# Global attention core: exponentials over three banks instead of two, values one triple later, a ring of eighteen probability blocks

**Profile.** How to read it: one execution, slowest core, us unless ns; L and a number is a source line. 1 busy time by engine, 2 the same in 40 slices (tenths; PEclk the granted TensorE clock), 3 DMA queues, 4 the chain that set the end, 5 groups by cost and what they waited for, 6 DMA issues and landing times.

```text
span 821.3 us, 12080 instructions
## 1 busy us (share of the span) xinstructions
PE 621.0 (76%) x4620; PEld 350.7 (43%) x4620; DVE 522.7 (64%) x968; ACT 414.3 (50%) x576; POOL 157.6 (19%) x147
## 2 busy tenths in 40 slices
PE   3936995865999999695899989934779947038991
PEld 1423774454787877222222222201423315037770
DVE  7999999589687767668453455135834566104775
ACT  2361110343577776735899989933546615103330
POOL 5710010339001000303000000002210000542654
PEclk9977997958899999867799999976979977559996
DMA  5004300200000000604610000000264100161530
GB/s 180 0 1 58 105 4 3 116 0 1 0 1 2 1 0 1 250 1 153 204 54 1 14 23 17 1 26 0 77 209 125 54 26 0 58 200 53 178 110 32
DMA packets 32425, 48.01 MB, mean 58 GB/s; under 512 B 13479, under 2 KB 18537, under 8 KB 31561
## 3 DMA queue, kind: packets, MB, share of 16 engines
q1 hardware_dynamic: 28737, 36.35, 14.0%
q0 software_dynamic: 3632, 10.90, 4.0%
HBM read 34.70 MB, written 10.34 MB: 55 GB/s over the span
## 4 chain that ended last, share of the span: by engine, by line
PE 47%; DVE 29%; ACT 7%; issue 7%; DMA 4%; POOL 3%; SPq 3%; POOLq 0%; ACTq 0%; DVEq 0%
PE banks L1312 7%; PE banks L1293 6%; PE banks L237 4%; ACT work L1345 4%; PE banks L238 4%; PE banks L239 4%; PE banks L1475 4%; DVE work L309 3%; PE banks L1485 3%; PE banks L1289 2%; DVE work L308 2%; PE banks L822 2%; POOL x_sorted L1564 2%; SPq L1094 1%; PE banks L279 1%
## 5 line engine op out<-in xcount | busy, mean ns | idle before, releaser
L1345 ACT ACTIVATE work<-banks 128x1024 f32<-128x1024 f32 (+2 forms) x192 | 173.4, 952 | 35.7 <-PE banks L1293 34.4
L1293 PE MATMUL banks<-half 32*128 32x512 f32 (+2 forms) x384 | 89.5, 490 | 14.6 <-POOL half L1038 6.7
L1312 PE MATMUL banks<-work,arena 128*32 128x512 f32 (+2 forms) x768 | 97.2, 579 | 2.6 <-DVE work L1382 2.1
L1293 PEld LDWEIGHTS banks<-half 32*128 32x128 f32 x384 | 35.7, 186 | 110.9 <-ACT work L1345 83.5
L1382 DVE TENSOR_TENSOR work<-work,cst 128x1024 f32<-128x1024 f32 x32 | 38.2, 1223 | 65.5 <-ACT work L1345 65.5
L899 ACT ACTIVATE arena<-banks,w_m_b 128x512 f32<-128x512 f32 x80 | 55.2, 690 | 44.9 <-PE banks L239 44.9
L237 PE MATMUL banks<-half 128*128 128x512 f32 x160 | 67.3, 421 | 4.0 <-ACT half L903 2.0
L238 PE MATMUL banks<-half 128*128 128x512 f32 x160 | 65.0, 406 | 0.0
L239 PE MATMUL banks<-half 128*128 128x512 f32 x160 | 64.8, 405 | 0.0
L960 DVE TENSOR_TENSOR arena<-arena,banks 128x512 f32<-128x512 f32 x64 | 44.0, 688 | 25.7 <-ACT arena L899 24.3
L883 DVE TENSOR_TENSOR half<-arena,half 128x512 fp32r<-128x512 f32 x74 | 52.8, 719 | 3.6 <-ACT half L909 2.2
(11 more groups left out here) (265 smaller groups left out, 1225.7 us busy)
## 6 DMA issues: line engine op xcount, KB each, us to landing
half<-q_parts SPq DMA_DIRECT2D x32, 256.0 KB, 3.9
q_parts<-half SPq DMA_DIRECT2D x16, 256.0 KB, 4.0
arena<-arena SPq DMA_DIRECT2D x64, 64.0 KB, 2.1
arena<-in_rope SPq DMA_DIRECT2D x2, 1536.0 KB, 8.5
half<-k_parts SPq DMA_DIRECT2D x16, 128.0 KB, 3.0
x_sorted<-in_empty SPq DMA_DIRECT2D x1, 1950.0 KB, 14.3
arena<-x_sorted SPq DMA_DIRECT2D x15, 130.0 KB, 3.8
w_m_w<-in_m_w SPq DMA_DIRECT2D x1, 1280.0 KB
```

Source lines behind the costliest of these rows:

```text
L1293: ins = pe.matmul(bank[kv][:, 0:4 * w].rearrange("p (h q) -> p h q", h=4), k_rows[n][r, b, k0:k0 + 128], q_rows[r, b, :, q0:q0 + w], start ...
L1312: ins = pe.matmul(bank[4 + o % 2][32 * kv:32 * kv + 32, 0:4 * w], vt[n][:, tile, kv, :], p[:, kv % 2 * CH:kv % 2 * CH + 4 * w], start=(kt ...
L1345: act.activation(p, two[hp][:, :, 0:4 * w], ACT.Exp, scale=HD ** -0.5).then_inc(exp_done, 1)
```

**Starting point.**

- median of 3 runs: 821.27 us (820.28 to 823.19)
- the profiled execution's own time, and its span: 823.19 us, 821.3 us
- PE (TensorE matmul) busy: 621.0 us, 76%
- PEld (TensorE weight load) busy: 350.7 us, 43%
- DVE (VectorE) busy: 522.7 us, 64%
- ACT (ScalarE) busy: 414.3 us, 50%
- POOL (GpSimd) busy: 157.6 us, 19%
- the global core, first exponential's start to last one's end: 390.4 to 537.6 us
- granted TensorE clock, 389.5 to 400 us, and 400 to 540 us: 0.52, and 1.00 of full speed

**Computes.**

```python
def sdpa(q, k, v, mask):
    scores = jnp.einsum('bhqd,bhkd->bhqk', q, k) / np.sqrt(HD).astype(np.float32)
    scores = jnp.where(mask, scores, jnp.float32(-1e+30))
    probs = jax.nn.softmax(scores, axis=-1)
    return jnp.einsum('bhqk,bhkd->bhqd', probs, v)
...
x = x + global_latent_attn(rmsnorm(x, norm1_w), g_wq, g_kv_down, g_k_up, g_v_up, g_wo)
x = x + local_gqa_attn(rmsnorm(x, norm2_w), l_wq, l_wk, l_wv, l_wo)
```

**Patch.** The global core gets programs of its own for TensorE and ScalarE. The 288 blocks of scores (72 units x 4 heads) are taken in 96 triples: TensorE fills banks 0 to 2 and banks 3 to 5 in turn, and ScalarE takes one exponential of 1536 columns over three banks. The exponentials go to a ring of 18 blocks (six triples; six blocks of it lie where the first rope table was). The values of a unit are computed once the triple after the one with its last block has its exponential done and the scores after that are issued. Sums of values now lie in banks 6 and 7, and the output projection uses whichever of the two has just been copied out; its place, and that of the addition to X, is 14 units behind the end for the second chunk and 10 for the others. The local core keeps its pairs and its order.

```diff
--- before.py
+++ after.py
@@ -186,8 +186,8 @@
         wts = {name: sb("w_" + name, list(dram[name].shape)) for name in dram
                if name.split("_")[0] in ("r1", "m1", "norm", "g", "l", "r2", "ids", "first")
                and name != "m1_w2"}
-        two = [stack.enter_context(nc.psum_tensor(f"banks{i}", [128, 2, CH], f32)) for i in range(4)]
-        bank = [two[i // 2][:, i % 2, :] for i in range(8)]
+        banks = stack.enter_context(nc.psum_tensor("banks", [128, 8, CH], f32))
+        bank = [banks[:, i, :] for i in range(8)]
         eps = sb("eps", [128, 3])
         ssm_bias = sb("ssm_bias", [128, MH])
         norm_w = sb("half_norm_w", [128, 2])[:, :]
@@ -972,6 +972,7 @@
         vt = [place(A0, B * NQT, KVH, 32), place(A0 + 2048, B * NLT * 2, KVH, 32)]
         A0 += 2048 + 128 * B * NLT * 2
         rope = [place(A0 + 3072 * n, 2, L + CH) for n in range(2)]
+        ring_end = place(A0, 6 * CH)
         A0 = -(-(A0 + 6144) // 8) * 8
         part_halves = [[place_half(A0 + CH * (2 * n + a), CH) for a in range(2)] for n in range(3)]
         A0 += 6 * CH
@@ -1071,7 +1072,7 @@
             def fetch_q(c):
 
                 if n == 1 and c == 0:
-                    sp.wait_ge(scores_ready, 2 * UG)
+                    sp.wait_ge(scores_ready, NTR)
                 for g in range(4):
                     there = q_dram[n][g % 2, :, tok(c)].rearrange("(h r) t -> r h t", h=4)
                     sp.dma_start(q_raw[g::4, c // 2, :, c % 2 * CH:c % 2 * CH + CH], there).then_inc(q_in[c], 16)
@@ -1241,6 +1242,7 @@
 
         UG, UL = len(units(0)), len(units(1))
         base_u, base_o = (0, UG), (0, len(tiles(0)))
+        NTR = 4 * UG // 3
         per_chunk = (NQT // 2, NLT)
 
         def span_of(n, o):
@@ -1261,11 +1263,101 @@
 
             return {u: o // per_chunk[n] for u, o in ends(n).items() if (o + 1) % per_chunk[n] == 0}
 
-        D_VALUES, D_COPY, D_NORM, D_OUT, D_SUM = 1, 2, 5, 9, 10
-
-        def pe_core(pe, n):
+        D_VALUES, D_COPY, D_NORM, D_SUM = 1, 2, 5, 10
+
+        def d_sum(n, c):
+
+            return 14 if (n, c) == (0, 1) else D_SUM
+
+        def triple_of(s):
+
+            return s // 3
+
+        def out_bank(c):
+
+            u = {c: u for u, c in chunk_ends(0).items()}[c] + d_sum(0, c) - 1
+            return (units(0)[u][0] if u < UG else len(tiles(0))) - 1
+
+        wo_after = [out_bank(c) for c in range(NCH)]
+
+        def ring(s, n):
+
+            s %= 18
+            return work[:, CH * s:CH * (s + n)] if s < 12 else ring_end[:, CH * (s - 12):CH * (s - 12 + n)]
+
+        def pe_global(pe):
+            U, TL, done_at = units(0), tiles(0), {}
+            for u, c in chunk_ends(0).items():
+                done_at[u + d_sum(0, c) - 1] = c
+
+            def scores(m):
+                if m == 0:
+                    pe.wait_ge(parts_ready, NIT)
+                if m == 1:
+                    pe.wait_ge(v_copied, 1)
+                if m >= 2:
+                    pe.wait_ge(exp_done, m - 1)
+                for s in range(3 * m, 3 * m + 3):
+                    kv, (o, kt) = s % 4, U[s // 4]
+                    b, t, _ = TL[o]
+                    if kv == 0 and kt == 0 and o % per_chunk[0] == 0:
+                        if t == 0:
+                            pe.wait_ge(k_in[b], 64)
+                        pe.wait_ge(q_in[o // per_chunk[0]], 64)
+                    r, q0 = slice(32 * kv, 32 * kv + 32), 128 * t
+                    ins = pe.matmul(bank[s % 6].rearrange("p (h q) -> p h q", h=4),
+                                    k_rows[0][r, b, 128 * kt:128 * kt + 128], q_rows[r, b, :, q0:q0 + 128],
+                                    start=True, stop=True)
+                ins.then_inc(scores_ready, 1)
+
+            def values(u):
+                o, kt = U[u]
+                b, t, nk = TL[o]
+                if kt == nk - 1:
+                    pe.wait_ge(masked, 2 * (o + 1))
+                else:
+                    pe.wait_ge(exp_done, triple_of(4 * u + 3) + 1)
+                if kt == 0 and o >= 2:
+                    pe.wait_ge(osb_ready, o - 1)
+                    if o - 2 in wo_after:
+                        pe.wait_ge(resid_ready, NCH * 2 + wo_after.index(o - 2) + 1)
+                for kv in range(KVH):
+                    ins = pe.matmul(bank[6 + o % 2][32 * kv:32 * kv + 32, :], vt[0][:, NQT * b + kt, kv, :],
+                                    ring(4 * u + kv, 1), start=(kt == 0), stop=(kt == nk - 1))
+                ins.then_inc(pv_done, 1)
+
+            def outputs(c):
+                pe.wait_ge(on_ready, c + 1)
+                pe.wait_ge(osb_ready, wo_after[c] + 1)
+                pe.matmul(bank[6 + wo_after[c] % 2][:, :], wts["g_o"][:, :], o_rows[c % 2], start=True, stop=True)\
+                    .then_inc(wo_ready, 1)
+
+            scores(0)
+            scores(1)
+            u = 0
+            for m in range(1, NTR + 2):
+                if m + 1 < NTR:
+                    scores(m + 1)
+                while u < len(U) and triple_of(4 * u + 3) == m - 2:
+                    values(u)
+                    if u in done_at:
+                        outputs(done_at[u])
+                    u += 1
+            outputs(NCH - 1)
+
+        def act_global(act):
+            for m in range(NTR):
+                act.wait_ge(scores_ready, m + 1)
+                if m >= 6:
+                    act.wait_ge(pv_done, (3 * m - 16) // 4 + 1)
+                b = 3 * (m % 2)
+                act.activation(ring(3 * m, 3).rearrange("p (k c) -> p k c", k=3), banks[:, b:b + 3, :],
+                               ACT.Exp, scale=HD ** -0.5).then_inc(exp_done, 1)
+
+        def pe_local(pe):
+            n = 1
...
-                    pe.wait_ge(exp_done, 2 * (base_u[n] + u) + hp - 1)
+                    pe.wait_ge(exp_done, NTR + 2 * u + hp - 1)
...
             scores(0, 0)
             scores(0, 1)
-            for u in range(len(U) + D_OUT):
+            for u in range(len(U) + D_SUM - 1):
                 if u + 1 < len(U):
                     scores(u + 1, 0)
                 if D_VALUES <= u < len(U) + D_VALUES:
                     values(u - D_VALUES)
                 if u + 1 < len(U):
                     scores(u + 1, 1)
-                if u - D_OUT in done_at:
-                    outputs(done_at[u - D_OUT])
-
-        def act_core(act, n):
-            U = units(n)
+                if u - D_SUM + 1 in done_at:
+                    outputs(done_at[u - D_SUM + 1])
+
+        def act_local(act):
+            n, U = 1, units(1)
             for u in range(len(U)):
                 w = span_of(n, U[u][0])[1]
                 for hp in range(2):
                     s = 2 * u + hp
-                    act.wait_ge(scores_ready, 2 * base_u[n] + s + 1)
+                    act.wait_ge(scores_ready, NTR + s + 1)
                     if s >= RING:
                         act.wait_ge(pv_done, base_u[n] + (s - RING) // 2 + 1)
                     p = probs[s % RING].rearrange("p (k c) -> p k c", k=2)[:, :, 0:4 * w]
-                    act.activation(p, two[hp][:, :, 0:4 * w], ACT.Exp, scale=HD ** -0.5).then_inc(exp_done, 1)
+                    act.activation(p, banks[:, 2 * hp:2 * hp + 2, 0:4 * w], ACT.Exp, scale=HD ** -0.5).then_inc(exp_done, 1)
 
         def dve_core(dve, n):
             U, E, done_at = units(n), ends(n), chunk_ends(n)
@@ -1352,7 +1438,7 @@
 
                 at, w = span_of(n, o)
                 dve.wait_ge(pv_done, base_u[n] + u + 1)
-                dve.tensor_copy(osb[o // per_chunk[n] % 2][:, :, at:at + w], bank[4 + o % 2][:, 0:4 * w]
+                dve.tensor_copy(osb[o // per_chunk[n] % 2][:, :, at:at + w], bank[(6, 4)[n] + o % 2][:, 0:4 * w]
                                 .rearrange("p (h q) -> p h q", h=4)).then_inc(osb_ready, 1)
 
             def weigh(c, part):
@@ -1370,21 +1456,23 @@
                 G = NCH * n + c
                 dve.wait_ge(wo_ready, G + 1)
                 dve.wait_ge(x_kept if n == 0 else x_added, NCH)
-                dve.tensor_tensor(X[:, tok(c)], X[:, tok(c)], bank[6 + G % 2][:, :], ADD).then_inc(resid_ready, 1)
-
-            for u in range(len(U) + D_SUM):
+                b = 6 + (G if n else wo_after[c]) % 2
+                dve.tensor_tensor(X[:, tok(c)], X[:, tok(c)], bank[b][:, :], ADD).then_inc(resid_ready, 1)
+
+            sum_at = {u + d_sum(n, c): c for u, c in done_at.items()}
+            for u in range(len(U) + D_SUM + 1):
                 if u - D_COPY in E:
                     copy_out(u - D_COPY, E[u - D_COPY])
                 if n == 0 and u < len(U) and u in E:
                     for hp in range(2):
-                        dve.wait_ge(exp_done, 2 * u + hp + 1)
-                        v = probs[(2 * u + hp) % RING].rearrange("p (k h q) -> p k h q", k=2, h=4)
+                        dve.wait_ge(exp_done, triple_of(4 * u + 2 * hp + 1) + 1)
+                        v = ring(4 * u + 2 * hp, 2).rearrange("p (k h q) -> p k h q", k=2, h=4)
```

(32 more changed lines are left out.)

**Outcome.** Run time went down by 0.65%.

The changed kernel takes 814.73 us (median of 11 runs, 811.86 to 819.49) against 820.3 us (median of 11, 818.81 to 823.19): a ratio of 0.9935, 95% interval 0.9915 to 0.9954, so 3.8 to 7.0 us faster.

What follows compares the result with a forecast made beforehand. The prediction took ScalarE to pace the global core, with TensorE close behind. 5.0 us from fewer instructions and 2.5 us from less idle time sum to 7.5 us, all on the path, giving 814 us, range 809 to 820.

Steps and rivals of the forecast that it cites:

- the instructions: Global core, ScalarE: 48 of 144 exponential instructions removed, about 0.105 us exposed each, gives 5.0 us.
- the waiting: Global core, ScalarE: its idle 11.3 us, of which 10.2 end with a score matmul, falls; 2.5 us in the sum.
- ScalarE sets the pace, with TensorE close behind: Global core: ScalarE's 144 exponentials, busy 138.0 us and idle 11.3 us, set the pace, with TensorE close behind.
- the fixed part of an exponential is 105 to 170 ns: Global core, ScalarE: fixed part 170 ns, about 105 ns exposed after overlap; 48 fewer give 5.0 us, or 8.2 us.
- three score matmuls together take 0.45 to 0.6 us: Global core, TensorE: matmuls of different row groups run together, so a unit takes 1.6 to 1.8 us against ScalarE's 1.85 us.
- the named way to a slower end: Global core, TensorE: third score matmul not beside the other two, 2.12 us a unit, about 825 us; slower 0.07.
- later values give the masks room, and idle time falls by 2 to 3 us: Global core: values one triple later give masks more room, cutting ScalarE's idle 11.3 us by 2 to 3 us.

**Why the prediction was right, and where its terms were wrong.**

It forecast 814 us, 7.5 us less than the 821.27 us then known, in a range of 809 to 820. The measured time is 814.73 us against 820.3 us, so the direction and the time were right, but the gain is 5.6 us (3.8 to 7.0) and the 7.5 us lie above it; the time came so close in part because the kernel before was itself measured 1 us faster. In the two traces the global core shrank by 8.0 us, and that this is near the sum is luck. The sum had two terms: the instructions gave half of theirs (2.4 us for 5.0), the waiting more than twice its own (5.8 us for 2.5), and the waiting that went was not the one that was named.

**The main cause.** In the kernel before, TensorE and ScalarE took turns: two units of the global core (a unit is one query tile against one key tile) lasted 3.95 us, made of 1.94 us of scores, values and scores on TensorE and two exponentials on ScalarE. In triples of banks the exponentials follow each other every 1.33 us and a unit takes 1.77 us instead of 1.98. Waiting is what the distance between two starts exceeds the unhindered one by (0.904 us for 1024 columns, 1.330 us for 1536); the part of it that is spread over the units fell from 10.3 to 0.4 us. The reason, as the chain gives it, is room: TensorE's 1.94 us don't fit into two exponentials of 1024 columns (2 x 0.904 = 1.81 us), but do fit into two of 1536 (2.66 us). The sizes agree when the hand-over is counted: new scores wait for the end of an exponential's record (1.03 us), so that 3 x 0.904 - 1.03 = 1.68 us are left until the third exponential after it is due, against 0.04 + 1.94 + 0.02 = 2.00 us of TensorE with its two hand-overs; ScalarE waits about that difference, 1.20 - 0.90 = 0.30 us, once in two units. That neither order nor distance by itself makes it was shown in the kernel before, with its pairs of banks kept: with the values behind both score pairs the kernel took 822.63 us, and with the values one unit later in a ring of 18 blocks 821.82 us, both the same as before within their intervals, and both with 1.98 us a unit. That it is not the number of instructions was shown with each exponential of the changed kernel given as two, 192 instead of 96: at 819.11 us it was still faster than the kernel before with 144.

What within the triples does it stays open. They give more room between hand-overs, and they also take work off TensorE, because three score matmuls last as long as two: by an estimate from the chains, 4/3 x 0.45 + 1.00 = 1.60 us a unit instead of 0.84 + 1.00 = 1.84 us, which in pairs is longer than ScalarE's 1.81 us whatever the turns. No run separates the two.

**That ScalarE sets the pace, with TensorE close behind: half right.** With each exponential of the kernel before cut by an eighth (that part of the softmax left out), only half of the saving came through: 1.98 us a unit became 1.87, where four exponentials in two units had each lost 0.106 us. The step took a ScalarE that is busy for 138.0 us and idle for 11.3 as the one that paces. TensorE was as busy (19.50 us, and ScalarE 19.44 us, in the 20 us from 410), and the chain went through both in turn.

**That the fixed part of an exponential is 105 to 170 ns, so that 48 instructions fewer give 5.0 to 8.2 us: too large.** With every exponential of the changed kernel given as two instructions a triple took 1.38 us instead of 1.33, so one instruction costs 0.050 us, and 48 give 2.4 us. The step took 170 ns from the lengths of records (743 ns at 688 columns, 1023 ns at 1024) and 65 ns off for overlap, since 147.3 us of records fill 138.0 us. That 65 ns is a mean over neighbours of which many wait; where one follows another at once, they start 904 ns apart and overlap by 1023 - 904 = 119 ns, which leaves 51. By busy time ScalarE's work seems to fall by 7.3 us (138.0 to 130.7), as if the step had been right; by starts its unhindered part falls by 2.5 us (130.2 to 127.7). The Trainium skill, in ScalarE: Activation LUTs, under "What ACT_TABLE_LOAD costs", gives an instruction with immediate scale and bias 186 ns beside 0.833 ns a column, and says that back-to-back instructions overlap by about 93 ns, which by an estimate from these two figures leaves 93 ns exposed. The 0.833 ns agree (0.426 us for 512 more columns here, 0.832 ns each); the estimated 93 ns don't hold for these exponentials, which read PSUM and write SBUF: they show 50.

**That three score matmuls together take 0.45 to 0.6 us: right.** They take 0.45 to 0.50 us, as two did, and the 288 of them fill 48.9 us instead of 69.2. The Trainium skill, in TensorE: Matmul & The Clock Gate, Part 3, says that matmuls in different row groups run at the same time; the trace agrees, with three that last 516 ns each and together fill 0.51 us (48.9 / 96). With that the named way to a slower end, a third matmul that runs alone, did not come about.

**That later values give the masks room, and idle time falls by 2 to 3 us: the right sign, from another wait.** The delay is indispensable in triples: without it the kernel took 829.64 us, 1.1% slower than before, with gaps at diagonal units and, behind them, a lower granted clock (0.90 over the core instead of 0.95). But it is not what made the kernel faster than the one before: in pairs, values one unit later gained nothing (821.82 us). Waiting over the whole core fell by 5.8 us, from 18.0 to 12.2, because 9.9 us of waiting spread over the units, mostly the turns, and 0.5 us in the first units went and 4.6 us came back in two places. One is the output projection: it now comes later than VectorE's place for the addition to X, so VectorE stands there with the next two masks behind it, 2.0 us for each of three chunks instead of 1.1. With the addition one unit later the kernel took 811.63 us and that wait fell to 0.8 us. The other is the start of the second batch, where the waiting grew from 1.7 to 3.5 us. About 0.7 us of that are the granted clock, which was 0.50 from 474 to 476 us after TensorE had waited 1.7 us for masks, and 1.00 there before; the rest was not taken apart.

**What to carry to other kernels.**

When two engines are both nearly 100% busy, look in the chain of waits whether one period goes through both. Then a saving on one comes through only in part, and larger pieces between hand-overs can help, so that the longest turn of one engine fits into the time the other takes for the buffered pieces. Price an instruction by the distance between starts, not by the length of its record, and don't add the busy times of two groups on one engine whose records overlap. And when one engine's work is delayed, move along whatever a third engine does in a fixed order: an addition that now waits for it can hold up masks that don't.

**What the runs showed of the hardware that was not expected.**

An exponential costs 0.050 us beside 0.83 ns a column when it follows another without waiting: 0.477 us for 512 columns, 0.798 us for 896, 0.904 us for 1024, 1.330 us for 1536, from start to start, while the records of the widest last 1.50 us on average. Reading three banks of PSUM in one instruction added nothing to that line.

Short waits of TensorE inside the core went with a lower clock behind them. In the changed kernel it waited 1.7 us for masks up to 472.1 us, and the granted clock was 0.50 from 474 to 476 us; with the values one triple sooner the clock's mean fell to 0.54 to 0.62 in five stretches of 3 to 6 us, each behind a wait for masks of 0.75 to 1.8 us. Eight value matmul records, 1.06 us at 1.00, took 1.51 and 1.69 us there in the changed kernel. Not every such wait did it: at the first projection, where TensorE stood for masks as well, the clock stayed at 1.00 from 425 to 436 us.
